# Attention scores ahead of the transposes on TensorE

## What was changed

In the loop over groups, the scores of the group two ahead are issued directly behind the mixing matmuls, and the transposes of the group before follow them; the weighting (group 0) and the projection (group 1) stay last. Nothing else is changed.

```diff
                     mixed(s, g % 2, 0, start)
                     mixed(s, g % 2, 1, start)
+                    if not (last and g >= NG - 2):
+                        scores(*((blk, g + 2) if g < NG - 2 else (blk + 1, g + 2 - NG)), False)
                     if not start:
                         transposed(s - 1, (g - 1) % NG, g > 1 or not first, None if first else blk)
-                    if not (last and g >= NG - 2):
-                        scores(*((blk, g + 2) if g < NG - 2 else (blk + 1, g + 2 - NG)), False)
                     if g == 0 and not first:
                         weighted(blk - 1)
                     if g == 1 and not first:
```

## The computation

```python
dots = jnp.einsum('bhnd,bhmd->bhnm', q, k)
attn_grass = jnp.einsum('bhnd,bhmd->bhnm', qgr, kgr) ** 2 * grassman_scale
a = jnp.concatenate([dots * scale, dots ** 2 * riem_scale, attn_grass], axis=1)
a = (a - bn_mean[:, None, None]) * inv + bn_beta[:, None, None]
a = jnp.einsum('oc,bcnm->bonm', conv_w, a) + conv_b[None, :, None, None]
a = jax.nn.softmax(a, axis=-1)
out = jnp.einsum('bhnm,bhmd->bhnd', a, v)
out = out.transpose(0, 2, 1, 3).reshape(b, n, c)
return out @ w_proj.T + b_proj
```

## The kernel as it stood

| | before |
|---|---|
| time, median of 3 runs | 6056.98 us (6053.6 to 6057.92) |
| profiled execution | 6061.92 us, its span 6060.1 us |
| TensorE busy | 5561.3 us, 92% |
| VectorE busy | 3977.9 us, 66% |
| ScalarE busy | 3331.1 us, 55% |
| GpSimd busy | 2412.5 us, 40% |
| granted TensorE clock, mean | 0.969 |
| in 500 us of attention (1500 to 2000) | TensorE busy 474.44 us, granted clock 0.99 |

### One profiled run, no edit

One profiled execution on the slowest core, in us unless ns is written; L12 is line 12 of the kernel. 1 busy time (PEld: TensorE's weight loads), 2 busy tenths in 40 slices (PEclk: granted clock), 3 DMA queues, 4 the chain that ended last, 5 costly groups with the idle time before them and its releaser, 6 DMA issues. The chain is left out here.

```text
span 6060.1 us, 132092 instructions
## 1 busy us (share of the span) xinstructions
PE 5561.3 (92%) x51718; PEld 3227.6 (53%) x51718; DVE 3977.9 (66%) x7081; ACT 3331.1 (55%) x4468; POOL 2412.5 (40%) x1397
## 2 busy tenths in 40 slices
PE   8716999999999999999999999999997999999999
PEld 5402555555455555455555555545554666666666
DVE  7774776767677676677767767767766555555554
ACT  2214665666666566566666656666653444544544
POOL 1233555555555555555555555555554000000000
PEclk9857999999999999999999999999998999999999
DMA  4635001000100100100000010010001000000000
GB/s 134 158 88 146 9 9 28 9 9 9 29 9 9 28 9 9 29 9 9 17 19 9 9 29 9 9 28 9 9 6 67 10 14 10 10 14 7 14 14 8
DMA packets 352209, 159.76 MB, mean 26 GB/s; under 512 B 291151, under 2 KB 332936, under 8 KB 346904
## 3 DMA queue, kind: packets, MB, share of 16 engines
q1 hardware_dynamic: 349640, 151.31, 10.6%
q0 software_dynamic: 1728, 6.29, 0.3%
q10 hardware_dynamic: 784, 1.41, 0.1%
HBM read 90.27 MB, written 51.90 MB: 23 GB/s over the span
## 5 line engine op out<-in xcount | busy, mean ns | idle before, releaser
L841 POOL TENSOR_TENSOR p_s_l<-p_dd,p_s_h 128x1024 f16<-128x1024 f32 x512 | 1091.9, 2133 | 1797.0 <-DVE p_s_h L947 1797.0
L884 ACT ACTIVATE p_p<-p_ps_a,p_bias 128x1024 f32<-128x1024 f32 x512 | 570.3, 1114 | 1399.2 <-DVE p_bias L960 1399.2
L1062 PE MATMUL p_ps_a<-p_s_h,p_mix_h 128*128 128x512 f16 x3072 | 1172.5, 382 | 31.9 <-ACT p_p L884 31.9
L1063 PE MATMUL p_ps_a<-p_s_h,p_mix_l 128*128 128x512 f16 x3072 | 1168.1, 380 | 0.0
L1064 PE MATMUL p_ps_a<-p_s_l,p_mix_h 128*128 128x512 f16 x3072 | 1167.7, 380 | 0.0
L843 POOL TENSOR_TENSOR p_s_l<-p_gg,p_s_h 128x1024 f16<-128x1024 f32 x512 | 1105.6, 2159 | 26.1 <-ACT p_gg L873 26.1
L951 DVE TENSOR_REDUCE p_mx<-p_ps_a 128x1 f32<-128x512 f32 x1024 | 705.0, 689 | 360.7 <-PE p_ps_a L1064 314.5
L947 DVE CAST p_s_h<-p_dd 128x1024 f16<-128x1024 f32 x512 | 356.4, 696 | 620.9 <-ACT p_dd L863 620.9
L1574 PE MATMUL p_ps_y<-p_w,p_g_hi 128*128 128x256 f16 x4096 | 682.9, 273 | 21.5 <-DVE p_o L1476 13.0
L1556 PE MATMUL p_ps_h<-p_x_hi,p_w 128*128 128x512 f16 x2048 | 646.0, 388 | 0.0
L976 DVE COPY p_pt<-p_ps_t 128x1024 f32<-128x1024 f32 x512 | 621.5, 1214 | 0.6 <-PE p_ps_t L1077 0.6
(11 more groups left out here) (168 smaller groups left out, 7282.6 us busy)
## 6 DMA issues: line engine op xcount, KB each, us to landing
p_q_bd<-parts_d SPq DMA_DIRECT2D x512, 64.0 KB, 2.4
qr_qt<-parts_d SPq DMA_DIRECT2D x32, 512.0 KB, 8.2
p_keys<-parts_d SPq DMA_DIRECT2D x64, 256.0 KB, 6.3
all_h<-p_hc SPq DMA_DIRECT2D x64, 128.0 KB, 2.0
v_d<-p_vs SPq DMA_DIRECT2D x64, 128.0 KB, 2.1
parts_d<-p_qt_hi SPq DMA_DIRECT2D x32, 256.0 KB, 3.3
parts_d<-p_qt_lo SPq DMA_DIRECT2D x32, 256.0 KB, 3.8
parts_d<-qr_hi SPq DMA_DIRECT2D x16, 512.0 KB, 5.7
```

Of the source, the lines that this page charges most:

```text
L841: nc.gpsimd.tensor_tensor(s_l[:, k, 1], dd[:], s_h[:, k, 1], ALU.subtract).then_inc(rl_done.sem, 1)
L884: nc.scalar.activation(p[:, g % 2].rearrange("p (h n) -> p h n", h=2), ps_a[:], ACT.Exp, scale=1 / MX, bias=bias[:, g % 2:g % 2 + 1], accu ...
L1062: pe.matmul(ps_a[:, mh], mix_h[:, kind], s_h[:, k, kind, mh], start=(kind == 0), stop=False)
L1063: pe.matmul(ps_a[:, mh], mix_l[:, kind], s_h[:, k, kind, mh], start=False, stop=False)
```

## Expected

The prediction took a ring of TensorE, VectorE and ScalarE work to bound the attention stage, TensorE's own order being almost as long. It summed 0.55 + 1.4 + 0.3 = 2.25 us a block, times 63: 142 us, so 6199 us (6130 to 6265).

## Measured

New time over old: 1.0128, so slower.

| | before | after |
|---|---|---|
| time, median | 6056.52 us (6053.6 to 6057.92, 4 runs) | 6134.18 us (6132.15 to 6134.62, 4 runs) |
| ratio to before | 1 | 1.0128, interval 1.0111 to 1.0146 |
| profiled execution's span | 6060.1 us | 6130.3 us |
| TensorE busy | 5561.3 us | 5606.8 us |
| VectorE busy | 3977.9 us | 3840.3 us |

The kernel became 77.7 us slower, 1.23 us for each of the 63 blocks that have a block before them. The clock is the same. The page of after (busy us, mean ns of one, idle before with its releaser) shows what moved: the copy of the transposes now waits for TensorE, 887.0 us in all, where it waited 0.6 us before.

The account below looks back on a forecast made before the run.

Parts of the forecast that it names:

- The main cause of the loss: Group 1: the projection waits for the copy of the transposes with no scores covering it, starting 1.4 us later per block.
- The steady group: Five of eight groups: scores wait about 0.15 us for the low part; turn grows 0.11 us, 0.55 us a block.
- the copy of the transposes comes later: Steady groups: the vector copy comes later, but mixing's first half still ends after it; no cost given.
- the ring that sets the turn: Attention stage: TensorE, VectorE and ScalarE work in a ring, one turn per 16 queries, 6.72 us when steady.
- Group 2: Group 2: the low part comes late, the transposes then follow the scores; estimated 0.3 us more a block.
- Group 0: Group 0: the weighting waits for a vector copy that other vector work delays anyway; no change.
- The strongest way to the other side: Attention stage: earlier scores let ScalarE and query transfers run ahead; 25 us less, 6032 us; chance of faster 0.05.

## Looking back

### Why the prediction was right, and why some of its terms were not

The forecast was slower, 6199 us with a range from 6130 to 6265; the measured 6134.18 us (before 6056.52) is slower, in the range, at its very edge. It had 2.25 us a block where 1.23 were lost. Below, a turn is the time on TensorE from one group's first mixing matmul to the next group's, read from the traces. A block has eight turns, and those of groups 3 to 7 are the steady ones.

**The main cause of the loss is right.** The kernel is slower because in group 1 the projection stands behind the vector copy of the transposes with no scores left to fill the time. It was said that the projection would for this reason start 1.4 us later. In the trace of after TensorE stands 1.41 us before the projection, and the turn of group 1 grew from 7.67 to 9.32 us, by 1.65. With the new order in group 1 alone the kernel took 6117.91 us against 6056.22: 62 of the 78 us that the kernel lost. The term was 0.25 us short. About 0.13 us of it is the stand of the scores for the low part, which group 1 has too and which the forecast counted only in the steady groups.

**The steady group is right.** The scores were to wait about 0.15 us for the low part of the dot products and the turn to grow by 0.11 us. They wait about 0.13 us, and the turn grew from 6.72 to 6.81 us. From the scores' start to the next mixing TensorE took 2.79 us, as in the forecast (1.77 for the scores, 0.97 for the transposes and 0.05 for one more switch between them). It was also right that the copy of the transposes comes later without holding up the steady turn: in after the cast behind it ends at 2027.94, and the first maximum starts at 2028.06, 2.14 us behind mixing, as it does in group 1, where VectorE has nothing else to do for 0.9 us before it. So the ring that sets the turn is now the first half of mixing, its maximum, the low part, the next scores and the transposes. Before, it went on to the second maximum and the exponentials.

**Group 2: the term that failed.** It was said to cost 0.3 us more, because the low part comes late there and transposes hide it no longer. Seen alone that holds: with the new order in all groups but group 1 the turn of group 2 grew from 7.39 to 7.79 us, and the kernel took 6091.61 us against 6056.22. But the forecast added the groups up as if they were apart. Group 2 before was 0.67 us over a steady turn, because on VectorE the maxima stood behind the last addition of the residual (L991), which itself stood until a GpSimd instruction had ended. This addition had not been read as a cost of the old order. Once the projection comes late, mixing is late too, the addition ends 2.1 us behind the start of mixing instead of 3.2, and the maxima no longer wait for it: the turn is 6.81 us, 0.58 less than before. With that addition moved out of the way in the old order the turn fell to 6.71 us and the kernel to 6012.03 us (before 6061.33). So 0.9 us a block, the difference of +0.3 and -0.58, was mis-sized here; it is most of the miss of 1.0 us.

**Group 0: about the right sum, by luck.** It was said to change nothing, since the weighting waits for a copy that other vector work delays anyway. Where the old order stands ahead of it, that is what happens: with the new order in group 0 alone the kernel took 6055.78 us against 6056.22. In the whole change the net is -0.23 us, but it is made of two large parts that nearly cancel, and neither was foreseen. The late transposes of groups 2 to 7 move VectorE's cast (L947) back, and with it GpSimd's subtractions, by 0.4 us against the start of mixing. In the old order the VectorE instruction that makes the denominators' tile (L967) started 0.22 us behind a GpSimd instruction and stood until this had ended, 2.06 us; now it starts 0.19 us ahead of it and takes 0.38 us. That gives back 1.69 us a block: with the new order in groups 2 to 7 alone, group 0 fell from 12.82 to 11.13 us and the kernel to 6000.94 us, 55 us under before. And then the copy is not delayed any more, so that the late transposes of group 0 are no longer free: with the new order there as well the turn is 12.58 us, 1.45 more.

That the collision with GpSimd is the cause of the 2.06 us is shown: in the old order, with one wait more on GpSimd that lets L967 go first, L967 took 0.29 us and the kernel 5948.33 us against 6061.33. The Trainium skill, "SBUF — State Buffer", section "Who interferes with whom", says that a VectorE instruction with two inputs in SBUF and a GpSimd instruction that reads SBUF exclude each other, and that the one which issues first keeps the other out until it has ended. The traces agree for VectorE as the one kept out: L967 ends 0.14 to 0.17 us past the end of the GpSimd instruction that it met, and the residual's addition 0.28 to 0.29 us, in all seven kernels in which each of them met one; the low part L940, which takes one of its two inputs from PSUM, took 1.21 to 1.23 us, beside GpSimd or not.

**What the order itself costs.** Set beside the old order with L967 free (59.73 us a block), the new order, in which L967 takes 0.38 us (62.74), is about 3.0 us a block longer: 1.54 in group 0, 1.65 in group 1, -0.58 in group 2, 0.43 in the rest. Before against after shows only 1.24 of it, since the old order carried the collision. The strongest way to the other side, that earlier scores let ScalarE run ahead, did not come: ScalarE takes the dot products only behind the exponentials, in after too (exponentials from 2031.28, squares from 2032.39, while the scores had started at 2029.93).

### What to carry to other kernels

When work is put ahead of a producer on the same engine, follow what hangs on the producer: here the transposes had two consumers on their own engine, the weighting and the projection, and the scores between had been hiding the copy to them. A bubble shifted into the next stage may fill a hole that was there already, so costs of neighbouring groups are not added before the holes of the old order are known. And an instruction whose time is far out of proportion to its size is to be looked at first: one wait on the engine that is off the critical path, so that it yields to a short instruction on it, was worth 113 us here, more than the whole change of order.

### What the runs showed of the hardware that was not expected

- A VectorE addition or multiplication of two SBUF tiles shows the time for which GpSimd keeps it out as its own busy time. The same 128x128 instruction (L967) took 0.29, 0.38 and 2.06 us, by when it started against GpSimd's 2.13 us instruction, and the 128x256 one (L991) 0.415, 1.30 and 2.08 us. VectorE's busy time fell from 3977.9 to 3840.3 us in the slower kernel for this reason and not by less work: L967 took 106 us less in all, L991 49 us less.
- The outcome hangs on small shifts: 0.22 us behind or 0.19 us ahead of GpSimd's start decided over 1.7 us, in the same way in each of the 31 or 32 blocks between 1500 and 3500 us.
